# A Mamba scan loop: the decay factors move from PSUM to SBUF, and some waits go

## The chip, the cores and the metric

One Trainium2 chip, one core of it. The metric is the device time of one execution in microseconds. The engines are named as the profile names them: PE (TensorE matmul; PEld is its weight load), DVE (VectorE), ACT (ScalarE), POOL (GpSimd) and SP (SyncE, which issues the DMAs). SBUF is the core's working memory, PSUM the smaller memory that PE writes its products to.

## The reference

A decoder of four blocks on x of shape (4, 512, 128): each block adds a self-attention-like part, a cross-attention and a feed-forward part to x. Only the first part of block 3 (`l3_attn`, a Mamba layer) matters here. With E = 256 channels, N = 16 states and R = 64:

```
dbc = x @ x_proj_w ; dt_r, Bm, Cm = split(dbc, [R, R + N])
dt  = softplus(dt_r @ dt_proj_w + dt_proj_b)
A   = -exp(A_log)
# for each step t:
dA = exp(dt_t[..., None] * A)
h  = dA * h + dt_t[..., None] * B_t[:, None, :] * x_t[..., None]
y  = einsum('ben,bn->be', h, C_t)
# at the end:
y + x * D ; times sigmoid(gate) ; @ out_proj_w + out_proj_b + residual
```

## The kernel before

All of x stays in SBUF, and all weights are brought in by a few large DMAs well ahead of their use. The four rows of the batch are computed in two **lanes**: lane 0 does rows 0 and 2, lane 1 rows 1 and 3. Each lane has its own four PSUM banks (`ps(0)` to `ps(3)`, 128 x 512 f32 each), its own scratch area in SBUF and its own semaphores.

The order on each engine is fixed before the program is built. Each stage gives one generator per engine; a `yield` ends a piece. `plan` runs all pieces of both lanes through a small model of time (`Meter`, `Pool`: a price for each instruction by its width) and takes, again and again, the piece that could begin first. The order that comes out is the order in which the instructions are issued, so a piece never overtakes one ahead of it on the same engine, and a changed price or a changed `yield` can change the order of the pieces from there on.

In `l3_attn` the 256 channels lie as C = 2 chunks of 128 partitions, and time lies along the free axis. After the projections (lines 2353 to 2384 and 2494 to 2528) the loop over the 16 states n runs, for each chunk c (i = 2n + c):

- PE, line 2391: a matmul that spreads row n of B over the partitions, into `ps(0)`. Signal `b_in_psum`.
- ACT, line 2454: copies it to SBUF, `bn[:, n % 2]`. Signal `bn_ready`.
- ACT, line 2465: `dA = exp(dt * A)` for each chunk, written to `ps(c)`, so over B in bank 0 and over C in bank 1. Signal `da_ready`.
- POOL, line 2486: `u[:, i % 3] = dtx[:, c] * bn[:, n % 2]`, all in SBUF. Signal `u_ready`.
- DVE, line 2535: the scan `h = dA * h + u` along time, reads `ps(c)` and `u[:, i % 3]`. Signal `scanned`.
- PE, line 2401: spreads row n of C, into `ps(1)`, once both scans have read `ps(c)`. Signal `c_in_psum`.
- DVE, line 2544: `hc[:, c] = h[:, c] * ps(1)`. Signal `hc_ready`.
- PE, line 2397: adds `hc[:, c]` to the sum in `ps(2 + c)` by a matmul with the identity (f32). Signal `state_added`.

The waits that hold this together: a B matmul waits for the first scan of the state before (line 2390); the C matmul for both scans of its own (line 2400); the exponential of chunk 0 for the copy of B out of the bank, and that of chunk 1 for the multiplies of the state before (lines 2461 to 2464); a product `u` for the scan three back, which frees its buffer (line 2485).

After this stage each lane goes on to `l3_xattn` and `l3_ffn`.

Of the kernel before, what the change touches and what calls it, by code (L numbers as in the profile page):

```python
# [11 lines left out]
ALU = mybir.AluOpType  # L12
ACT = mybir.ActivationFunctionType
AX = mybir.AxisListType

P = 128
B = 4
T = 512
# [380 lines left out]
class Net:  # L399
# [33 lines left out]
    def sb(self, name, shape, dt=F32):  # L433
        at = self.take(int(np.prod(shape[1:])) * {F32: 4, BF16: 2, U8: 1}[dt])
        return self.nc.alloc_sbuf_tensor_at(name, shape, dt, offset=at)
# [1891 lines left out]
def l3_attn(net, ln, row, s, sb, enter):  # L2327
    w, ps, x = net.w, ln.bank, net.x[:, row, :, :]
    norm = ln.norm
    C, NS, R = A3_C, A3_N, A3_R  # L2330
# [9 lines left out]
    logs = sb("logs", [P, C, T])  # L2340
    dt = sb("dt", [P, C, T])
    bn = sb("bn", [P, 2, T])
    d = sb("d", [P, C, T])
    u = sb("u", [P, 3, T])
    h = sb("h", [P, C, T])
    hc = sb("hc", [P, C, T])
    z, e = sb("z", [P, C, T]), sgc
    dtx = xp[:, :, PAD:]
    hn = h[:, 0, :].rearrange("p (t d) -> p t d", t=NT)
    hT = hc[:, 0, :]  # L2350
# [4 lines left out]
    def tensor(pe):  # L2355
        enter(pe)
        yield from norm_tensor(ln, s, pe, ps(0), src=hn, tag="inner_")
        yield
        pe.wait_ge(*s.at("hT_ready", 1))
        for c in range(2 * C):  # L2360
            pe.matmul(ps(proj_bank[c]), w("a3_win", c * P, (c + 1) * P), hT, start=True, stop=True).then_inc(*s.up("proj_in_psum"))  # L2361

        pe.wait_ge(*s.at("pad_ready", 1))
        for c in range(C):
            yield
            pe.wait_ge(*s.at("xp_ready", c + 1))
            pe.wait_ge(*s.at("sigmoids_ready", c + 1))
            for j in range(A3_K):
                k = A3_K * c + j
                last = pe.matmul(ps(conv_bank[c]), w("a3_cw", k * P, (k + 1) * P), xp[:, c, j:j + T], start=(j == 0), stop=(j == A3_K - 1))  # L2370
            last.then_inc(*s.up("conv_in_psum"))
        for c in range(C):
            yield
            pe.wait_ge(*s.at("xs_ready", c + 1))
            pe.matmul(ps(1)[0:R, :], w("a3_wx", c * 160, c * 160 + R), xs[:, c, :], start=(c == 0), stop=(c == C - 1))
            last = pe.matmul(ps(2)[0:96, :], w("a3_wx", c * 160 + R, (c + 1) * 160), xs[:, c, :], start=(c == 0), stop=(c == C - 1))
        last.then_inc(*s.up("dbc_in_psum"))
        yield
        pe.wait_ge(*s.at("dbc_ready", 1))
        pe.wait_ge(*s.at("sigmoids_ready", C))  # L2380
        for c in range(C):
            pe.matmul(ps(dt_bank[c]), w("a3_wdt", c * P, (c + 1) * P), dbc[0:R, :], start=True, stop=True).then_inc(*s.up("dt_in_psum"))  # L2382
        yield
        pe.wait_ge(*s.at("parts_ready", 1))
        pe.wait_ge(*s.at("z_ready", C))
        for n in range(NS + 1):
            if n < NS:
                yield
                if n >= 1:
                    pe.wait_ge(*s.at("scanned", C * (n - 1) + 1))  # L2390
                pe.matmul(ps(0), net.w16("part16")[0:96, n:n + 1].to_broadcast([96, P]), parts[:, :], start=True, stop=True)\
                  .then_inc(*s.up("b_in_psum"))
            if n >= 1:
                for c in range(C):
                    yield
                    pe.wait_ge(*s.at("hc_ready", C * (n - 1) + c + 1))
                    pe.matmul(ps(2 + c), w("ident"), hc[:, c, :], start=(n == 1), stop=(n == NS)).then_inc(*s.up("state_added"))  # L2397
            if n < NS:
                yield
                pe.wait_ge(*s.at("scanned", C * (n + 1)))  # L2400
                pe.matmul(ps(1), net.w16("part16")[0:96, NS + n:NS + n + 1].to_broadcast([96, P]), parts[:, :], start=True, stop=True)\  # L2401
                  .then_inc(*s.up("c_in_psum"))
        yield from norm.tensor(pe, ps(1), norm.to_come)
        yield
        pe.wait_ge(*s.at("yT_ready", C))
        for t in range(NT):
            for c in range(C):
                last = pe.matmul(ps(0)[:, tile(t)], yT[:, c, tile(t)], w("a3_wout", c * D, (c + 1) * D),
                                 start=(c == 0), stop=(c == C - 1))
        last.then_inc(*s.up("y_in_psum"))  # L2410

    def scalar(act):
        enter(act)
        st = ln.act_steps
        yield
        act.wait_ge(*s.at("inner_normT_in_psum", 1))
        act.activation(hT, ps(0), ACT.Identity, bias=w("a3_b"), scale=w("a3_g")).then_inc(*s.up("hT_ready"))
        for c in range(C):
            yield
            act.wait_ge(*s.at("proj_in_psum", c + 1))  # L2420
            act.activation(xp[:, c, PAD:], ps(proj_bank[c]), ACT.Identity, bias=w("a3_bin", c, c + 1)).then_inc(*s.up("xp_ready"))
        for c in range(C):
            yield
            act.wait_ge(*s.at("proj_in_psum", C + c + 1))
            act.activation(sg[:, c, :], ps(proj_bank[C + c]), ACT.Sigmoid, bias=w("a3_bin", C + c, C + c + 1))\
               .then_inc(*s.up("sigmoids_ready"))
        for c in range(C):
            yield
            act.wait_ge(*s.at("conv_in_psum", c + 1))
            act.activation(sgc[:, c, :], ps(conv_bank[c]), ACT.Sigmoid, bias=w("a3_cb", c, c + 1)).then_inc(*s.up("conv_sigmoid"))  # L2430
        yield
        act.wait_ge(*s.at("dbc_in_psum", 1))
        act.activation(dbc[:, :], ps(1)[0:R, :], ACT.Copy).then_inc(*s.up("dbc_ready"))
        yield
        act.wait_ge(*s.at("dt_in_psum", C))
        for c in range(C):
            st.step(act.activation(e[:, c, :], ps(dt_bank[c]), ACT.Abs, bias=w("a3_bdt", c, c + 1)))
        for c in range(C):
            act.activation(z[:, c, :], ps(dt_bank[c]), ACT.Identity, bias=w("a3_bdt", c, c + 1)).then_inc(*s.up("z_ready"))
        st.wait()  # L2440

        act.preload_act_table_set("natural_log_exp_and_others")
        for c in range(C):
            act.activation(e[:, c, :], e[:, c, :], ACT.Exp, scale=-1.0).then_inc(*s.up("e_ready"))
        yield
        act.wait_ge(*s.at("e_ready", C))
        for c in range(C):
            act.activation(logs[:, c, :], e[:, c, :], ACT.Ln, bias=1.0).then_inc(*s.up("ln_ready"))
        for n in range(NS):
            yield  # L2450
            act.wait_ge(*s.at("b_in_psum", n + 1))
            if n >= 2:
                act.wait_ge(*s.at("u_ready", C * (n - 1)))
            act.activation(bn[:, n % 2, :], ps(0), ACT.Copy).then_inc(*s.up("bn_ready"))  # L2454
            for c in range(C):
                i = C * n + c
                yield
                if n == 0:
                    act.wait_ge(*s.at("dt_ready", c + 1))

                if c == 0:
                    act.wait_ge(*s.at("bn_ready", n + 1))
                elif n >= 1:
                    act.wait_ge(*s.at("hc_ready", C * n))
                act.activation(ps(c), dt[:, c, :], ACT.Exp, scale=net.a3[:, c, n:n + 1]).then_inc(*s.up("da_ready"))  # L2465
        yield from norm.scalar(act, ps(1), norm.to_come)

    def gpsimd(g):
# [19 lines left out]
    def vector(v):  # L2488
# [38 lines left out]
        for n in range(NS):  # L2527
            for c in range(C):
                i = C * n + c
                yield  # L2530
                v.wait_ge(*s.at("da_ready", i + 1))
                v.wait_ge(*s.at("u_ready", i + 1))
                if n >= 1:
                    v.wait_ge(*s.at("hc_ready", C * (n - 1) + c + 1))
                v.tensor_tensor_scan(h[:, c, :], ps(c), u[:, i % 3, :], 0.0, ALU.mult, ALU.add).then_inc(*s.up("scanned"))  # L2535
            yield
            v.wait_ge(*s.at("c_in_psum", n + 1))
            for c in range(C):
                i = C * n + c
                yield  # L2540
                v.wait_ge(*s.at("scanned", i + 1))
                if n >= 1:
                    v.wait_ge(*s.at("state_added", C * (n - 1) + c + 1))
                v.tensor_tensor(hc[:, c, :], h[:, c, :], ps(1), ALU.mult).then_inc(*s.up("hc_ready"))  # L2544
# [499 lines left out]
def width(ap):  # L3044
    return int(np.prod(ap.shape[1:]))
# [10 lines left out]
class Meter:  # L3056
# [41 lines left out]
        return self.work(0.2 + 0.0011 * width(out))  # L3098

    def tensor_tensor_scan(self, out, in0, in1, initial, op0, op1):  # L3100
        return self.work(0.2 + 0.002 * width(out))

    def tensor_reduce(self, out, in_, axis, op, apply_absolute_value=False):
        return self.work(0.16 + 0.00104 * width(in_))
# [212 lines left out]
```

## Time and profile before

| | |
|---|---|
| median of 3 runs | 2219.69 us (2219.15 to 2224.2) |
| the profiled execution | 2224.2 us, its span 2222.4 us |
| busy: PE, DVE, ACT, POOL | 1832.2, 1571.4, 1013.1, 576.0 us |
| mean granted clock of TensorE | 0.875 of full |

Busy time is that of one engine over the whole span, and engines overlap. All times in the rows are microseconds from the start of the span unless marked ns. A row with `x2` in the timeline is two neighbours shown as one; its time runs from the start of the first to the end of the last. The durations of neighbours on DVE overlap by some hundredths of a microsecond, so the cost of an instruction in an unbroken sequence is the distance of its start from the next start.

### The profile page before, as it was taken

What the parts mean: (1) busy time and instruction counts of PE and PEld (TensorE: products, weight loads), DVE (VectorE), ACT (ScalarE), POOL (GpSimd) and SP (SyncE); (2) the same over time, 40 slices, a digit from 0 to 9 for tenths busy, and PEclk for the clock granted to TensorE, in tenths of its full rate; (3) what the DMA queues carried; (4) which work ended last, traced back from release to release, by engine and by line L of the source; (5) the groups of instructions that cost most, each with busy time, mean ns of one, the idle gap of its engine ahead of it and who ended that gap; (6) DMA issues with size and microseconds to landing.
All of it is one profiled execution on the core that took longest, in us unless ns stands there. A gap on an engine that the chain in (4) does not pass through costs nothing. (4 is left out here: it accounts for less than half of the span.)

```text
span 2222.4 us, 31006 instructions
## 1 busy us (share of the span) xinstructions
PE 1832.2 (82%) x11250; PEld 1038.7 (47%) x11250; DVE 1571.4 (71%) x3582; ACT 1013.1 (46%) x1678; POOL 576.0 (26%) x564
## 2 busy tenths in 40 slices
PE   4778888888978988999999778777887787788873
PEld 2445463646455332367777556655642232233331
DVE  5665857667586969853545796887459978984666
ACT  1225546464644181843333445453155546526552
POOL 0001414233243010010000555552114634631000
PEclk8979999999999596899999888887587987999975
DMA  4001304031222000000000000000000000000000
GB/s 178 1 0 25 86 10 101 1 77 35 52 58 96 1 2 1 1 34 1 1 1 1 1 1 1 1 1 1 1 0 0 1 0 0 1 0 1 1 1 19
DMA packets 19223, 44.18 MB, mean 20 GB/s; under 512 B 5323, under 2 KB 7935, under 8 KB 18047
## 3 DMA queue, kind: packets, MB, share of 16 engines
q1 hardware_dynamic: 19071, 42.20, 6.7%
q8 instruction: 90, 1.47, 0.3%
q14 instruction: 62, 0.51, 0.1%
HBM read 17.02 MB, written 1.05 MB: 8 GB/s over the span
## 5 line engine op out<-in xcount | busy, mean ns | idle before, releaser
L605 POOL TENSOR_SCALAR lane_next_rstd<-lane_next_mv 128x4 f32<-128x4 f32 x48 | 11.8, 247 | 679.5 <-DVE lane_next_mv L582 679.5
L2397 PE MATMUL lane_banks<-l_attn_lane_hc,base 128*128 128x512 f32 x256 | 149.2, 692 | 41.9 <-DVE l_attn_lane_hc L2544 41.9
L2486 POOL TENSOR_TENSOR l_attn_lane_u<-l_attn_lane_xp,l_attn_lane_bn 128x512 f32<-128x512 f32 x128 | 140.5, 1117 | 133.2 <-ACT l_attn_lane_bn L2454 104.4
L2535 DVE TENSOR_TENSOR_SCAN l_attn_lane_h<-lane_banks,l_attn_lane_u 128x512 f32<-128x512 f32 x128 | 152.1, 1206 | 1.7 <-POOL l_attn_lane_u L2486 1.6
L1732 ACT ACTIVATE l_ffn_lane_hT<-lane_banks,weights 128x512 f32<-128x512 f32 x128 | 87.8, 687 | 141.6 <-PE lane_banks L1686 141.0
L1778 DVE SCALAR_TENSOR_TENSOR l_ffn_lane_eo<-lane_banks,l_ffn_lane_sel,l_ffn_lane_eo 128x128 f32<-128x128 f32 x224 | 62.9, 343 | 105.3 <-PE lane_banks L1708 104.7
L1530 ACT ACTIVATE l_attn_lane_ex<-lane_banks 128x512 f32<-128x512 f32 x160 | 84.2, 673 | 98.0 <-PE lane_banks L1444 97.3
L1708 PEld LDWEIGHTS lane_banks<-weights,l_ffn_lane_hT 128*128 128x128 f32 x1024 | 119.8, 192 | 16.0 <-issue 12.3
L1708 PE MATMUL lane_banks<-weights,l_ffn_lane_hT 128*128 128x128 f32 x1024 | 122.9, 277 | 0.8 <-DVE l_ffn_lane_eo L1778 0.8
L2465 ACT ACTIVATE lane_banks<-l_attn_lane_dt,a 128x512 f32<-128x512 f32 x128 | 88.1, 691 | 52.2 <-DVE l_attn_lane_hc L2544 46.3
L2058 POOL TENSOR_TENSOR l_attn_lane_qb<-l_attn_lane_qT,base 128x512 f32<-128x512 f32 x64 | 88.9, 1401 | 63.5 <-PE lane_banks L1946 52.2
L592 DVE TENSOR_SCALAR lane_rows<-x,lane_next_mv,lane_next_rstd 128x128 f32<-128x128 f32 x192 | 71.3, 440 | 46.6 <-POOL lane_next_rstd L606 46.2
L2397 PEld LDWEIGHTS lane_banks<-l_attn_lane_hc,base 128*128 128x128 f32 x256 | 45.6, 207 | 119.4 <-DVE l_attn_lane_hc L2544 104.9
L1590 DVE TENSOR_REDUCE l_attn_lane_mx<-lane_banks 128x2 f32<-128x768 f32 (+3 forms) x128 | 96.2, 814 | 2.9 <-PE lane_banks L1463 2.6
L1153 POOL TENSOR_TENSOR f_attn_lane_work<-f_attn_lane_work,f_attn_lane_rden 128x512 f32<-128x512 f32 x64 | 67.5, 1058 | 103.0 <-DVE f_attn_lane_rden L1194 103.0
L2544 DVE TENSOR_TENSOR l_attn_lane_hc<-l_attn_lane_h,lane_banks 128x512 f32<-128x512 f32 x128 | 82.7, 665 | 3.0 <-PE lane_banks L2401 2.6
L2702 ACT ACTIVATE l_xattn_lane_ex<-lane_banks 77x1024 f32<-77x1024 f32 x64 | 61.9, 1015 | 42.0 <-PE lane_banks L2634 42.0
L1138 ACT ACTIVATE f_attn_lane_work<-f_attn_lane_work 128x512 f32<-128x512 f32 x64 | 40.3, 629 | 86.9 <-DVE f_attn_lane_work L1203 86.9
L1007 PE MATMUL lane_banks<-f_attn_lane_hT,weights 128*128 128x512 f32 x128 | 66.4, 629 | 12.1 <-DVE f_attn_lane_work L1178 9.0
L2072 POOL TENSOR_TENSOR l_attn_lane_sc<-l_attn_lane_sc,l_attn_lane_wt 128x1024 f32<-128x1024 f32 (+2 forms) x48 | 58.5, 1245 | 60.3 <-DVE l_attn_lane_wt L2166 60.0
L1946 PEld LDWEIGHTS lane_banks<-l_attn_lane_kall,l_attn_lane_qb 128*128 128x128 f32 x512 | 71.8, 203 | 0.8
L1036 PE MATMUL lane_banks<-f_attn_lane_kT,f_attn_lane_qT 64*64 64x128 f32 (+1 forms) x1024 | 70.9, 282 | 0.0
(527 smaller groups left out, 4554.7 us busy)
## 6 DMA issues: line engine op xcount, KB each, us to landing
f_attn_lane_vb<-f_attn_lane_work SPq DMA_DIRECT2D x192, 64.0 KB, 2.0
weights<-packed SPq DMA_DIRECT2D x1, 4564.5 KB, 13.6
f_attn_lane_work<-f_attn_lane_work SPq DMA_DIRECT2D x64, 64.0 KB, 2.0
f_attn_lane_vb<-f_attn_lane_va SPq DMA_DIRECT2D x8, 512.0 KB, 4.6
f_attn_lane_vb<-f_attn_lane_va SPq DMA_DIRECT2D x8, 384.0 KB, 5.9
weights<-packed SPq DMA_DIRECT2D x1, 2320.0 KB, 8.0
weights<-packed SPq DMA_DIRECT2D x1, 2091.0 KB, 13.7
weights<-packed SPq DMA_DIRECT2D x1, 1263.0 KB, 5.5
```

Source lines behind the costliest of these rows:

```text
L592: v.tensor_scalar(m.xn[:, t, :], m.x[:, t, :], ln.next_mv[:, t, 0:1], ln.next_rstd[:, t:t + 1], ALU.subtract, ALU.mult).then_inc(m.normed, 1)
L1530: act.activation(ex[:, slot(j, i), :], turn((j, i)), ACT.Exp, scale=scale).then_inc(*s.up("exp_done"))
L1590: v.tensor_reduce(mx[:, j, t, 2 * b:2 * b + 2], banks(2 * b, 2)[:, :, 0:to], AX.X, ALU.max).then_inc(*s.up("row_max"))
L1708: last = pe.matmul(ps(2)[:, tile(t)], hT[:, n % 2, c, tile(t)], w("m1_w2", (2 * (e - 1) + c) * D, (2 * (e - 1) + c + 1) * D), start=(c == ...
L1732: act.activation(hT[:, n % 2, c, :], ps(c), ACT.Relu, bias=w("m1_b1", b, b + 1)).then_inc(*s.up("hidden_ready"))
L1946: last = pe.matmul(bank[:, g, :], qb[:, j % 2, tile(g)], kall[:, j, :], start=False, stop=(g == 3))
L2058: g_.tensor_tensor(qb[:, j % 2, :].rearrange("p (h q) -> p h q", h=A2_H), bc(qT[:, 32 * j:32 * j + 32], A2_H), w("headmask").rearrange("p ...
L2397: pe.matmul(ps(2 + c), w("ident"), hc[:, c, :], start=(n == 1), stop=(n == NS)).then_inc(*s.up("state_added"))
L2465: act.activation(ps(c), dt[:, c, :], ACT.Exp, scale=net.a3[:, c, n:n + 1]).then_inc(*s.up("da_ready"))
L2486: g.tensor_tensor(u[:, i % 3, :], dtx[:, c, :], bn[:, n % 2, :], ALU.mult).then_inc(*s.up("u_ready"))
L2535: v.tensor_tensor_scan(h[:, c, :], ps(c), u[:, i % 3, :], 0.0, ALU.mult, ALU.add).then_inc(*s.up("scanned"))
L2544: v.tensor_tensor(hc[:, c, :], h[:, c, :], ps(1), ALU.mult).then_inc(*s.up("hc_ready"))
```

## The change

The decay factors `dA` get three buffers of their own in SBUF, `da[:, i % 3]`, and no longer lie in PSUM. The scan reads both its inputs from SBUF. An exponential now waits only for the scan three back, a B matmul for the copy of the B before, and the C matmul is issued in one piece with the second identity matmul of the state before, with no wait of its own. The buffer `d` of the preamble shares the place of `da`. The planner's price of a scan goes from 0.2 + 0.002 to 0.2 + 0.0025 us per element of width.

```diff
-    d = sb("d", [P, C, T])
+    da = sb("da", [P, 3, T])
...
-    z, e = sb("z", [P, C, T]), sgc
+    z, e, d = sb("z", [P, C, T]), sgc, da
...
                 if n >= 1:
-                    pe.wait_ge(*s.at("scanned", C * (n - 1) + 1))
+                    pe.wait_ge(*s.at("bn_ready", n))
                 pe.matmul(ps(0), net.w16("part16")[0:96, n:n + 1].to_broadcast([96, P]), parts[:, :], start=True, stop=True)\
                   .then_inc(*s.up("b_in_psum"))
...
             if n < NS:
-                yield
-                pe.wait_ge(*s.at("scanned", C * (n + 1)))
                 pe.matmul(ps(1), net.w16("part16")[0:96, NS + n:NS + n + 1].to_broadcast([96, P]), parts[:, :], start=True, stop=True)\
                   .then_inc(*s.up("c_in_psum"))
...
                 if n == 0:
                     act.wait_ge(*s.at("dt_ready", c + 1))
-
-                if c == 0:
-                    act.wait_ge(*s.at("bn_ready", n + 1))
-                elif n >= 1:
-                    act.wait_ge(*s.at("hc_ready", C * n))
-                act.activation(ps(c), dt[:, c, :], ACT.Exp, scale=net.a3[:, c, n:n + 1]).then_inc(*s.up("da_ready"))
+                if i >= 3:
+                    act.wait_ge(*s.at("scanned", i - 2))
+                act.activation(da[:, i % 3, :], dt[:, c, :], ACT.Exp, scale=net.a3[:, c, n:n + 1]).then_inc(*s.up("da_ready"))
...
-                v.tensor_tensor_scan(h[:, c, :], ps(c), u[:, i % 3, :], 0.0, ALU.mult, ALU.add).then_inc(*s.up("scanned"))
+                v.tensor_tensor_scan(h[:, c, :], da[:, i % 3, :], u[:, i % 3, :], 0.0, ALU.mult, ALU.add).then_inc(*s.up("scanned"))
...
     def tensor_tensor_scan(self, out, in0, in1, initial, op0, op1):
-        return self.work(0.2 + 0.002 * width(out))
+        return self.work(0.2 + 0.0025 * width(out))
```

## Rows read from the trace of the kernel before

**Rows 1.** Busy time of each engine in stretches of the last block: us, engines, PEclk, DMA share, GB/s.

```profile
1652.00:1699.00 47.00, 36.17 (x63) 11.51 (x62) 38.11 (x48) 30.39 (x41) 18.10 (x16) 0.72 0.00 0
1699.00:1781.00 82.00, 65.48 (x146) 18.73 (x145) 81.98 (x97) 44.80 (x70) 49.27 (x47) 0.99 0.00 1
1826.00:1873.00 47.00, 36.21 (x63) 11.49 (x63) 37.83 (x50) 31.32 (x43) 15.15 (x13) 0.72 0.00 0
1873.00:1955.00 82.00, 65.44 (x148) 18.70 (x147) 81.98 (x98) 44.68 (x71) 49.28 (x47) 0.99 0.00 1
```

**Rows 2.** Groups of instructions, 1699 to 1781: busy us, mean ns | idle before, releaser.

```profile
L2535 DVE TENSOR_TENSOR_SCAN l_attn_lane_h<-lane_banks,l_attn_lane_u 128x512 f32<-128x512 f32 x47 | 55.7, 1205 | 0.0
L2397 PE MATMUL lane_banks<-l_attn_lane_hc,base 128*128 128x512 f32 x99 | 53.0, 640 | 16.3 <-DVE l_attn_lane_hc L2544 16.3
L2486 POOL TENSOR_TENSOR l_attn_lane_u<-l_attn_lane_xp,l_attn_lane_bn 128x512 f32<-128x512 f32 x47 | 50.3, 1092 | 34.2 <-ACT l_attn_lane_bn L2454 34.2
L2465 ACT ACTIVATE lane_banks<-l_attn_lane_dt,a 128x512 f32<-128x512 f32 x47 | 32.4, 691 | 20.7 <-DVE l_attn_lane_hc L2544 19.9
L2544 DVE TENSOR_TENSOR l_attn_lane_hc<-l_attn_lane_h,lane_banks 128x512 f32<-128x512 f32 x49 | 31.4, 661 | 0.0
```

**Rows 3.** Timeline of DVE, one round: start, us, instruction.

```profile
1719.99 2.33 DVE L2535 TENSOR_TENSOR_SCAN l_attn_lane_h<-lane_banks,l_attn_lane_u 128x512 f32<-128x512 f32 x2
1722.24 0.66 DVE L2544 TENSOR_TENSOR l_attn_lane_hc<-l_attn_lane_h,lane_banks 128x512 f32<-128x512 f32 x1
1722.82 1.21 DVE L2535 TENSOR_TENSOR_SCAN l_attn_lane_h<-lane_banks,l_attn_lane_u 128x512 f32<-128x512 f32 x1
1723.95 1.25 DVE L2544 TENSOR_TENSOR l_attn_lane_hc<-l_attn_lane_h,lane_banks 128x512 f32<-128x512 f32 x2
1725.13 1.21 DVE L2535 TENSOR_TENSOR_SCAN l_attn_lane_h<-lane_banks,l_attn_lane_u 128x512 f32<-128x512 f32 x1
1726.26 0.65 DVE L2544 TENSOR_TENSOR l_attn_lane_hc<-l_attn_lane_h,lane_banks 128x512 f32<-128x512 f32 x1
1726.84 1.21 DVE L2535 TENSOR_TENSOR_SCAN l_attn_lane_h<-lane_banks,l_attn_lane_u 128x512 f32<-128x512 f32 x1
```

**Rows 4.** Waits of DVE, 1652 to 1987: us in total, times, longest.

```profile
DVE l_attn_lane_hc L2544 <- PE lane_banks L2401: 2.6, 5, 0.9
```

**Rows 5.** Timeline of DVE and POOL, 1656 to 1659.5.

```profile
1656.80 0.69 DVE L2526 TENSOR_TENSOR l_attn_lane_xp<-l_attn_lane_dt,l_attn_lane_xs 128x512 f32<-128x512 f32 x1
1657.41 0.68 DVE L2519 TENSOR_TENSOR l_attn_lane_logs<-l_attn_lane_logs,l_attn_lane_d 128x512 f32<-128x512 f32 x1
1658.12 1.46 DVE L2522 SCALAR_TENSOR_TENSOR l_attn_lane_dt<-l_attn_lane_z,l_attn_lane_logs 128x512 f32<-128x512 f32 x1
...
1657.63 1.41 POOL L2486 TENSOR_TENSOR l_attn_lane_u<-l_attn_lane_xp,l_attn_lane_bn 128x512 f32<-128x512 f32 x1 [2.79 <-DVE l_attn_lane_xp L2526]
```

**Rows 6.** Timeline of DVE and POOL, 1779 to 1783.5.

```profile
1781.40 1.48 DVE L2550 TENSOR_TENSOR l_attn_lane_logs<-l_attn_lane_logs,l_attn_lane_sg 128x512 f32<-128x512 f32 x1
...
1780.20 2.14 POOL L2486 TENSOR_TENSOR l_attn_lane_u<-l_attn_lane_xp,l_attn_lane_bn 128x512 f32<-128x512 f32 x2 [4.18 <-ACT l_attn_lane_bn L2454]
```

**Rows 7.** One line of ACT: duration ns min/median/max.

```profile
L2444 ACT ACTIVATE l_attn_lane_sgc<-l_attn_lane_sgc x8: 612/621/630, 1648.3 to 1851.8; 128x512 f32<-128x512 f32 x8
```

**Rows 8.** Timeline of PE, 1684 to 1698, and 1717.81.

```profile
1687.56 3.78 PE L2397 MATMUL lane_banks<-l_attn_lane_hc,base 128*128 128x512 f32 x4 [0.35 <-DVE l_attn_lane_hc L2544]
1696.44 0.64 PE L2401 MATMUL lane_banks<-l_attn_lane_parts,weights 96*128 96x512 bf16 x1
1696.87 0.64 PE L2391 MATMUL lane_banks<-l_attn_lane_parts,weights 96*128 96x512 bf16 x1
...
1717.81 1.98 PE L2397 MATMUL lane_banks<-l_attn_lane_hc,base 128*128 128x512 f32 x4
```

**Rows 9.** Busy time of PE in two stretches: us, busy, PEclk, DMA share, GB/s.

```profile
1682.00:1699.00 17.00, 12.35 (x16) 0.50 0.00 0
2125.00:2135.00 10.00, 6.60 (x52) 1.00 0.00 0
```

## The prediction

> **What bounds the kernel now.** I read the busy time by stretch first, because the share of DVE over the whole span says nothing about this loop. The loop runs twice (rows 0 and 1 of the batch, then rows 2 and 3), and each time has three parts: lane 0 alone in it while lane 1 is in its preamble (1652 to 1699), both lanes in it (1699 to 1781), lane 1 alone at its end (from 1781). In the middle part DVE is busy 81.98 of 82 us, and the same again in 1873 to 1955, while PE, ACT and POOL have room: 65.5, 44.8 and 49.3 us of 82 [rows 1]. So DVE sets the pace there, with nothing between its instructions; while lane 0 is alone it is busy 38.1 of 47 us.
>
> Next the groups of that stretch: DVE does only scans (47, 1205 ns) and multiplies (49, 661 ns), with no idle ahead of either. All the waits that the change takes away belong to other engines: ACT's exponentials stand 19.9 us for the multiplies of line 2544, and POOL 34.2 us for the copy of B [rows 2]. None of that reaches DVE.
>
> Then one round in the timeline, that is one state n of each lane, four scans and four multiplies. From the first scan at 1719.99 to the same one a round later at 1726.84 are 6.85 us [rows 3]. The distance of starts gives what an instruction costs: a scan 1.13 (1722.82 to 1723.95), one multiply 0.57 to 0.58 (1722.24 to 1722.82), two 1.18 (1723.95 to 1725.13). 4 x 1.13 + 0.58 + 1.18 + 0.58 is 6.86. The order of the round: scan, scan, multiply, scan, two multiplies, scan, multiply. The two stretches of 82 us hold 164 / 6.85 = 23.9 rounds, 96 of the 128 scans (4 batch rows x 16 states x 2 chunks).
>
> **The change part by part.**
>
> *The waits that go.* The exponentials, the B matmul and the C matmul can come earlier. In the middle part that is worth nothing: DVE is busy all the time and stays the cover. Outside it the profile shows one wait of DVE that goes, from 1652 to 1987 in both passes, the multiply waiting for the C matmul, 2.6 us in 5 waits [rows 4]. The C matmul also no longer stands behind pieces of the other lane that are put ahead of it; I allow another 0.4. Together -3. Bounds: 0, and -6 if each of the waits had a second one behind it.
>
> *ACT writes `dA` to SBUF.* An exponential from SBUF to SBUF is 621 ns in the preamble [rows 7], against 691 ns into PSUM [rows 2]. ACT idles 37 us of 82 [rows 1], so 0. The wait for the scan three back has two scans' time in hand.
>
> *The scan reads `dA` from SBUF.* This is the edit that touches the bound. The trace has no scan with both inputs in SBUF, but it has other DVE instructions with two SBUF inputs beside POOL's products, and they don't run at the same time. A product of POOL is 1.09 us undisturbed [rows 2]. One that began at 1657.63, inside the DVE instruction of line 2519 (1657.41, ends 1658.09), ended at 1659.04: 0.95 after that DVE instruction ended. And the DVE instruction of line 2522, begun at 1658.12 inside that product, took 1.46 us where its neighbours take 0.69, and ended at 1659.58: 0.54 after the product [rows 5]. Again at 1781: the instruction of line 2550 (1.48 us, ends 1782.88) ends 0.54 after a pair of products that ends at 1782.34 [rows 6]. So each waits until the other has finished, in turns. The multiplies of line 2544, with one input in PSUM, take 0.65 to 0.66 us beside the same products and pay nothing [rows 3]; nor does the scan as it is.
>
> The Trainium skill says this too (SBUF — State Buffer, "Who interferes with whom"): a DVE instruction with two SBUF inputs contends with a GpSimd instruction that reads SBUF, and whoever is first holds the shared port for the whole instruction. By this rule taken to the letter nothing overlaps at the handover (a round of 8.80, worked out from rows below); the trace agrees that they exclude each other, and shows a handover a little shorter than the two durations.
>
> The price, from those rows. A scan costs 1.13 where a two-SBUF instruction costs 0.61 (1656.80 to 1657.41), so a held scan ends 0.54 + (1.13 - 0.61) = 1.06 after the product. With a product held by each scan in turn, one scan's end to the next scan's end is 0.95 + 1.06 = 2.01 us, unless DVE has more than 0.95 us of multiplies between. In three of the four gaps of the round it has 0 or 0.58, so these cost 2.01 each; in the gap with two multiplies (1.18) the product ends under them, and it costs 1.18 + 1.13 = 2.31. The round: 3 x 2.01 + 2.31 = 8.34 us, against 6.85: +1.49, or 0.37 a scan. Times 23.9 rounds: +35.6 us.
>
> Bounds. Below: 0, if a scan, which takes an input pair in 1.13 / 0.58 = two times the time of a multiply, lets the products in between. Above: no overlap at the handover, 4 scans at 1.13 and 4 products at 1.07 (2.14 for two [rows 6]) one after the other, 8.80 a round, +1.95, times 23.9 = +46.6. I take the handover as the rows show it, since it is the same to 0.01 us in two places with different lines.
>
> *The other 32 scans.* They lie mostly where DVE is idle 9 of 47 us and POOL has fewer products in the way (18.1 and 15.2 us busy of 47) [rows 1]. All held alike would be 32 x 0.37 = +12; none, 0. I take half: +6.
>
> *Who waits behind.* In a round of 8.34 us POOL needs 4 products, most of them held: at about 2.0 us each it is nearly full, but it may run up to three ahead, and B is copied two states ahead, so it should not starve the scans. PE has 65.5 us of work per 12 rounds, which now take 100 us.
>
> *The planner.* Nothing ahead of `l3_attn` can change its order, since the pieces are placed in order of time. From there the dearer scan and the missing `yield` may move pieces; I put that at 0 with 4 either way.
>
> The Trainium skill also has a rule that speaks for the change: VectorE: DVE Perf Modes ("The TRN2 errata — SBUF-src ops pay a fixed extra latency per instruction") gives a fixed 58 cycles for SBUF to SBUF and 120 from PSUM, at 0.96 GHz, so by that page a scan would become 0.065 us cheaper, an estimate of -8 for 128 scans. The trace does not agree: an instruction with two SBUF inputs costs 0.61 us in an unbroken sequence, one with an input in PSUM 0.58 [rows 3, 5].
>
> **Sum.** +35.6 + 6 - 3 = +38.6. The profiled execution took 2224.2 us (span 2222.4), so the same execution would be 2262.8. It is the slowest of the three runs shown, 4.5 us over their median; against the median 2219.7 the sum gives 2258.3, and I predict **2258 us**.
>
> **Rivals.**
>
> *The clock.* With rounds of 8.34 us PE is busy 65.5 / 100 = 65% instead of 80%. Where it was busy 12.35 of 17 us just ahead of the loop, the granted clock was 0.50, that is 1.2 GHz; yet it held 1.00 at 6.60 of 10 near the end [rows 9]. At 1.2 GHz two identity matmuls take 3.78 us instead of 1.98, and the short B and C matmuls start 0.43 apart [rows 8], so a round needs 2 x 3.78 + 4 x 0.43 = 9.3 us, and PE becomes the bound. The loop as it is kept 0.99 with PE waiting 16.3 us of 82 for DVE [rows 1, 2], so I expect a fall in stretches at most: all of it would be (9.3 - 6.85) x 23.9 = +58.6, with +3 for the rest 2281; half of it 2270. 15%.
>
> *The scan isn't held* (the other side). If at half pace it shares with POOL, the middle part stays at 6.85 a round and only the -3 is left: 2217, no change that can be told. For it: no scan of this kind is in the trace. Against: all other two-input forms were held, a multiply and a two-step form alike. It decides if the round stays under 6.9. 9%.
>
> *No overlap at the handover*: round 8.80, 46.6 + 6 - 3 = +49.6: 2269. For it: a product that is released only by a scan's end can't have begun its setup. Against: both places in [rows 5, 6]. 12%. The page on SBUF of the Trainium skill, read strictly, is this case.
>
> *The scan gets cheaper*, by not reading PSUM, and isn't held. By the nearest rows it would cost what the two-SBUF form differs from the multiply, +0.03; for a gain that can be told, (6.7 - 3) / 128 = 0.03 a scan the other way is needed, and twice that gives 2219.7 - 3 - 7.7 = 2209. 4%. The Trainium skill's rule on the fixed latency, above, is this case.
>
> **How the numbers follow.** The forecast, held by turns, has 60%, with its own range 2245 to 2269 (the 32 scans at 0 or +12, the planner, the waits). 2240 to 2280 adds the clock and the full handover, and leaves out the two cases without a hold and the sum of both costs: 84% in it. To tell a change from none takes about 0.3%, 6.7 us: slower 87% (60 + 15 + 12), the same 8%, faster 5%.
>
> **What would show it.** In the profile after: the scans of line 2535 (`h<-da,u`) with a mean of 1.5 to 1.6 us in the middle part and a minimum near 1.2; the products of line 2486 at 1.5 to 2.1 us instead of 1.09; multiplies still at 0.66; rounds of 8.3 to 8.4; each middle part about 100 us instead of 82; what is behind the loop as long as before; the exponentials at 0.62. If the scans stay at 1.21 the hold is wrong. If PEclk in the middle is 0.5 to 0.8 and DVE waits for PE, it is the clock. What would make the whole wrong is an order of pieces in which the products fall under the multiplies.

## The result and the profile after

| | before | changed |
|---|---|---|
| median | 2221.24 us (4 runs, 2219.15 to 2224.2) | 2261.73 us (4 runs, 2258.79 to 2263.94) |
| ratio to before | | 1.0178, 95% interval 1.0165 to 1.0192 |
| profiled execution, its span | 2224.2, 2222.4 us | 2266.29, 2264.5 us |

The change costs 40 us, 1.8%. The forecast was 2258 us. The busy time by stretch, cut at the same events as [rows 1] (until lane 1 is in the loop, both lanes in it), shows where:

```profile
1652.00:1693.00 41.00, 30.94 (x60) 10.38 (x58) 35.12 (x43) 29.92 (x41) 17.35 (x13) 0.79 0.00 0
1693.00:1792.00 99.00, 65.67 (x132) 25.61 (x132) 98.45 (x93) 37.76 (x64) 70.11 (x46) 0.78 0.00 1
1846.00:1888.00 42.00, 31.94 (x60) 10.74 (x60) 35.33 (x47) 31.05 (x44) 15.11 (x12) 0.78 0.00 0
1888.00:1987.00 99.00, 65.48 (x133) 25.78 (x133) 98.59 (x92) 37.76 (x64) 70.00 (x46) 0.78 0.00 0
```

The middle part is 99 us where it was 82, twice, and DVE is still busy through it (98.45 of 99). PE is busy for 65.7 us as before (65.5), at a granted clock of 0.78 instead of 0.99. The groups of the first middle part, to be set against [rows 2]:

```profile
L2530 DVE TENSOR_TENSOR_SCAN l_attn_lane_h<-l_attn_lane_da,l_attn_lane_u 128x512 f32<-128x512 f32 x48 | 74.4, 1606 | 0.5 <-PE lane_banks L2399 0.5
L2481 POOL TENSOR_TENSOR l_attn_lane_u<-l_attn_lane_xp,l_attn_lane_bn 128x512 f32<-128x512 f32 x46 | 71.2, 1582 | 25.2 <-ACT l_attn_lane_bn L2452 25.2
L2397 PE MATMUL lane_banks<-l_attn_lane_hc,base 128*128 128x512 f32 x89 | 59.0, 778 | 33.3 <-DVE l_attn_lane_hc L2539 33.2
L2460 ACT ACTIVATE l_attn_lane_da<-l_attn_lane_dt,a 128x512 f32<-128x512 f32 x43 | 28.4, 714 | 1.7 <-DVE l_attn_lane_h L2530 1.7
L2539 DVE TENSOR_TENSOR l_attn_lane_hc<-l_attn_lane_h,lane_banks 128x512 f32<-128x512 f32 x45 | 27.6, 670 | 0.0
L2452 ACT ACTIVATE l_attn_lane_bn<-lane_banks 128x512 f32<-128x512 f32 x21 | 12.3, 592 | 51.3 <-PE lane_banks L2391 51.3
```

The scan went from 1205 to 1606 ns in the mean and POOL's product from 1092 to 1582, while the multiply, whose one input still comes from PSUM, stayed at 670 (661). The exponential became 23 ns longer (714), not shorter. DVE's own waits in the loop are nearly gone. Of the 2.6 us for the C matmul [rows 4] 1.0 is left (line 2399 is the C matmul here), now recorded ahead of a scan:

```profile
DVE l_attn_lane_h L2530 <- PE lane_banks L2399: 1.0, 2, 0.5
DVE l_attn_lane_h L2530 <- ACT l_attn_lane_da L2460: 0.3, 2, 0.2
```

So none of the loss is idle time of DVE: it lies inside the scans. All 128 scans, before and changed (the busy time counts overlaps of neighbours once, so the means are compared):

```profile
L2535 DVE TENSOR_TENSOR_SCAN l_attn_lane_h<-lane_banks,l_attn_lane_u 128x512 f32<-128x512 f32 x128 | 152.1, 1206 | 1.7 <-POOL l_attn_lane_u L2486 1.6
L2530 DVE TENSOR_TENSOR_SCAN l_attn_lane_h<-l_attn_lane_da,l_attn_lane_u 128x512 f32<-128x512 f32 x128 | 191.6, 1541 | 1.4 <-PE lane_banks L2399 1.0 <-ACT l_attn_lane_da L2460 0.3
```

That is 128 x (1.541 - 1.206) = +42.9 us, in an execution whose span is 42.1 longer. About 96 of them lie in the middle parts and have 96 x (1.606 - 1.205) = +38.5; the other 32 have the rest, about +4.4. The timeline shows how. DVE first, then POOL (a row with `x4` is four neighbours):

```profile
1752.15 2.45 DVE L2539 TENSOR_TENSOR l_attn_lane_hc<-l_attn_lane_h,lane_banks 128x512 f32<-128x512 f32 x4
1754.52 4.56 DVE L2530 TENSOR_TENSOR_SCAN l_attn_lane_h<-l_attn_lane_da,l_attn_lane_u 128x512 f32<-128x512 f32 x4
1759.00 2.45 DVE L2539 TENSOR_TENSOR l_attn_lane_hc<-l_attn_lane_h,lane_banks 128x512 f32<-128x512 f32 x4
1761.37 7.91 DVE L2530 TENSOR_TENSOR_SCAN l_attn_lane_h<-l_attn_lane_da,l_attn_lane_u 128x512 f32<-128x512 f32 x4
1769.20 2.45 DVE L2539 TENSOR_TENSOR l_attn_lane_hc<-l_attn_lane_h,lane_banks 128x512 f32<-128x512 f32 x4
1771.57 1.21 DVE L2530 TENSOR_TENSOR_SCAN l_attn_lane_h<-l_attn_lane_da,l_attn_lane_u 128x512 f32<-128x512 f32 x1
...
1751.10 3.06 POOL L2481 TENSOR_TENSOR l_attn_lane_u<-l_attn_lane_xp,l_attn_lane_bn 128x512 f32<-128x512 f32 x2
1759.10 12.11 POOL L2481 TENSOR_TENSOR l_attn_lane_u<-l_attn_lane_xp,l_attn_lane_bn 128x512 f32<-128x512 f32 x8 [4.94 <-ACT l_attn_lane_bn L2452]
```

The round is not that of [rows 3]. The planner has put four scans and then four multiplies, and two rounds repeat as one pattern: 1754.52 to 1771.57 is 17.05 us, 8.53 a round where it was 6.85. The first four scans cost 4.48 us (1754.52 to 1759.00), 1.12 each, as if nothing had changed. The next four cost 7.83 (1761.37 to 1769.20), 1.96 each: one product of POOL fits in ahead of every one of them. The rows also show why the first four are free. POOL ends a pair at 1754.16, then stands still for 4.94 us until 1759.10, because it waits for the copy of B. The copy waits for PE:

```profile
ACT l_attn_lane_bn L2452 <- PE lane_banks L2391: 135.8, 34, 10.0
POOL l_attn_lane_u L2481 <- ACT l_attn_lane_bn L2452: 107.0, 23, 7.4
```

and PE has the B matmul (line 2391) of the next state behind identity matmuls, which here run at the lower clock (3.78 us for two, as the first row of [rows 8]) and which wait for DVE's block of multiplies (from 1752.15): the first of them begins at 1752.86, when the first multiply is done:

```profile
1752.86 3.78 PE L2397 MATMUL lane_banks<-l_attn_lane_hc,base 128*128 128x512 f32 x4 [5.60 <-DVE l_attn_lane_hc L2539]
1756.43 0.63 PE L2399 MATMUL lane_banks<-l_attn_lane_parts,weights 96*128 96x512 bf16 x1
1756.86 1.31 PE L2397 MATMUL lane_banks<-l_attn_lane_hc,base 128*128 128x512 f32 x2
1758.01 0.38 PE L2391 MATMUL lane_banks<-l_attn_lane_parts,weights 96*128 96x512 bf16 x1
```

### The profile page after: what moved, and what is told of

The parts are those of the page before. It is cut to its first block and busy times, and to the rows that moved or that the text cites. A ratio compares the mean times of both kernels' runs of the same rounds, so it can differ in the third digit from the quotient of the medians.

```text
span 2264.5 us, 31026 instructions
## 1 busy us (share of the span) xinstructions
PE 1835.5 (81%) x11246; PEld 1057.8 (47%) x11250; DVE 1616.6 (71%) x3582; ACT 1004.9 (44%) x1678; POOL 626.0 (28%) x564
## 5 line engine op out<-in xcount | busy, mean ns | idle before, releaser
L2397 PE MATMUL lane_banks<-l_attn_lane_hc,base 128*128 128x512 f32 x256 | 167.4, 768 | 85.5 <-DVE l_attn_lane_hc L2539 85.2
L2481 POOL TENSOR_TENSOR l_attn_lane_u<-l_attn_lane_xp,l_attn_lane_bn 128x512 f32<-128x512 f32 x128 | 188.3, 1501 | 123.6 <-ACT l_attn_lane_bn L2452 107.0
L2530 DVE TENSOR_TENSOR_SCAN l_attn_lane_h<-l_attn_lane_da,l_attn_lane_u 128x512 f32<-128x512 f32 x128 | 191.6, 1541 | 1.4 <-PE lane_banks L2399 1.0
L2397 PEld LDWEIGHTS lane_banks<-l_attn_lane_hc,base 128*128 128x128 f32 x256 | 57.6, 241 | 159.0 <-DVE l_attn_lane_hc L2539 123.5
L2452 ACT ACTIVATE l_attn_lane_bn<-lane_banks 128x512 f32<-128x512 f32 x64 | 37.6, 591 | 142.6 <-PE lane_banks L2391 135.8
L2460 ACT ACTIVATE l_attn_lane_da<-l_attn_lane_dt,a 128x512 f32<-128x512 f32 x128 | 85.3, 714 | 10.2 <-DVE l_attn_lane_dt L2517 6.7
L2697 ACT ACTIVATE l_xattn_lane_ex<-lane_banks 77x1024 f32<-77x1024 f32 x64 | 61.9, 1016 | 42.9 <-PE lane_banks L2629 42.9
L1138 ACT ACTIVATE f_attn_lane_work<-f_attn_lane_work 128x512 f32<-128x512 f32 x64 | 40.3, 629 | 89.7 <-DVE f_attn_lane_work L1203 89.7
```

Of the source, the lines that this page charges most:

```text
L2460: act.activation(da[:, i % 3, :], dt[:, c, :], ACT.Exp, scale=net.a3[:, c, n:n + 1]).then_inc(*s.up("da_ready"))
L2481: g.tensor_tensor(u[:, i % 3, :], dtx[:, c, :], bn[:, n % 2, :], ALU.mult).then_inc(*s.up("u_ready"))
L2530: v.tensor_tensor_scan(h[:, c, :], da[:, i % 3, :], u[:, i % 3, :], 0.0, ALU.mult, ALU.add).then_inc(*s.up("scanned"))
L2697: act.activation(ex[:, half, 2 * e:2 * e + 2, :], banks(2 * e, 2)[0:S2, :, :], ACT.Exp, scale=scale).then_inc(*s.up("exp_done"))
```

## The experiments

All are set against runs of the kernel before on the same chip. The change has three parts, the operand, the waits and the planner's price; this is what their combinations gave:

| operand of the scan | waits | price | ratio to before | interval |
|---|---|---|---|---|
| PSUM | old | new | 1.0078 | 1.0061 to 1.0094 |
| SBUF | old | old | 1.0218 | 1.0198 to 1.0238 |
| SBUF | old | new | 1.0299 | 1.0276 to 1.0322 |
| SBUF | new | old | 1.0178 | 1.0147 to 1.0210 |
| SBUF | new | new (the change) | 1.0178 | 1.0165 to 1.0192 |

The new waits with `dA` in PSUM weren't tried: `dA` lies in the banks of B and C there, and the old waits are what keeps them apart.

### The SBUF operand alone

```diff
     d = sb("d", [P, C, T])
+    da = d
...
-                act.activation(ps(c), dt[:, c, :], ACT.Exp, scale=net.a3[:, c, n:n + 1]).then_inc(*s.up("da_ready"))
+                act.activation(da[:, c, :], dt[:, c, :], ACT.Exp, scale=net.a3[:, c, n:n + 1]).then_inc(*s.up("da_ready"))
...
-                v.tensor_tensor_scan(h[:, c, :], ps(c), u[:, i % 3, :], 0.0, ALU.mult, ALU.add).then_inc(*s.up("scanned"))
+                v.tensor_tensor_scan(h[:, c, :], da[:, c, :], u[:, i % 3, :], 0.0, ALU.mult, ALU.add).then_inc(*s.up("scanned"))
```

> The kernel before with one thing changed: the exponentials write to two SBUF buffers instead of PSUM and the scan reads them there; all waits, all prices and so the order on every engine stay as before (scan, scan, multiply, scan, two multiplies, scan, multiply). Theory 'held by turns': scan and product of POOL exclude each other, so the round goes from 6.85 to 8.34 us, mean scan in the middle part near 1.58 us, total +36 to +45 us over the kernel before, 2257 to 2266. Rival 'the order': the loss of the changed kernel comes from its new order (four scans, four multiplies) and the later B copies; then this one costs under +15. Rival 'no overlap at the handover': round 8.80, about +50.

Measured: 2267.95 us, 1.0218 (1.0198 to 1.0238), +48 us; a little over what was expected. The 128 scans, at 1521 ns in the mean, have 40.3 of it; the rest is not in the scans. The order of [rows 3] is kept, so this is the round that the prediction worked out:

```profile
1731.62 1.21 DVE L2536 TENSOR_TENSOR_SCAN l_attn_lane_h<-l_attn_lane_d,l_attn_lane_u 128x512 f32<-128x512 f32 x1
1732.75 0.66 DVE L2545 TENSOR_TENSOR l_attn_lane_hc<-l_attn_lane_h,lane_banks 128x512 f32<-128x512 f32 x1
1733.33 3.44 DVE L2536 TENSOR_TENSOR_SCAN l_attn_lane_h<-l_attn_lane_d,l_attn_lane_u 128x512 f32<-128x512 f32 x2
1736.69 0.65 DVE L2545 TENSOR_TENSOR l_attn_lane_hc<-l_attn_lane_h,lane_banks 128x512 f32<-128x512 f32 x1
1737.27 1.46 DVE L2536 TENSOR_TENSOR_SCAN l_attn_lane_h<-l_attn_lane_d,l_attn_lane_u 128x512 f32<-128x512 f32 x1
1738.66 1.25 DVE L2545 TENSOR_TENSOR l_attn_lane_hc<-l_attn_lane_h,lane_banks 128x512 f32<-128x512 f32 x2
1739.84 1.21 DVE L2536 TENSOR_TENSOR_SCAN l_attn_lane_h<-l_attn_lane_d,l_attn_lane_u 128x512 f32<-128x512 f32 x1
```

From 1731.62 to the same scan at 1739.84 are 8.22 us; eleven rounds in a row take 92.5 us, 8.41 each, where the prediction had 8.34. The scans are no longer alike, and differ as the gaps of the prediction do: the one behind two multiplies is free (1.13 us to the next start, 1731.62 to 1732.75); of the two that follow one multiply, each pays for the part of a product that the multiply doesn't cover (1.39, 1737.27 to 1738.66, where 2.01 - 0.58 = 1.43 was worked out); the one with no multiply ahead of it pays for a whole one (3.36 for the pair in the row of 3.44 us, 1733.33 to 1736.69, where 1.43 + 2.01 was worked out). In the mean over the middle part:

```profile
L2536 DVE TENSOR_TENSOR_SCAN l_attn_lane_h<-l_attn_lane_d,l_attn_lane_u 128x512 f32<-128x512 f32 x40 | 61.7, 1561 | 0.0
```

The operand alone costs more than the whole change. The rival "the order" is out as the cause of the loss.

### The changed kernel with a narrow product of POOL

```diff
-                g.tensor_tensor(u[:, i % 3, :], dtx[:, c, :], bn[:, n % 2, :], ALU.mult).then_inc(*s.up("u_ready"))
+                k = T if i < 3 else 60
+                g.tensor_tensor(u[:, i % 3, 0:k], dtx[:, c, 0:k], bn[:, n % 2, 0:k], ALU.mult).then_inc(*s.up("u_ready"))
```

> The changed kernel, with POOL's product computed over 60 of 512 columns from the fourth on (the rest of u keeps old values, so this part of the work is left out); its price in the planner is kept, so the order is that of the changed kernel. Theory 'held': what holds a scan is POOL reading SBUF, so nearly all scans fall back to 1.19 to 1.25 us (a short product can still hold one by 0.2 to 0.3) and the time to 2218 to 2228. Rival 'a scan with two SBUF inputs is slower in itself': scans stay at 1.5 us and the time at 2255 to 2262. Rival 'the order': time stays near 2255 with scans at 1.2 and DVE idle.

Measured: 2214.69 us, 0.9973 (0.9963 to 0.9982). All of the loss is gone, with the operand still in SBUF and the order of the changed kernel; it is even a little faster than the 2218 us that were expected at least. A round of four scans and four multiplies is 6.85 us again (1741.36 to 1748.21), in the order of the changed kernel:

```profile
1741.36 4.56 DVE L2531 TENSOR_TENSOR_SCAN l_attn_lane_h<-l_attn_lane_da,l_attn_lane_u 128x512 f32<-128x512 f32 x4
1745.84 2.45 DVE L2540 TENSOR_TENSOR l_attn_lane_hc<-l_attn_lane_h,lane_banks 128x512 f32<-128x512 f32 x4
1748.21 4.61 DVE L2531 TENSOR_TENSOR_SCAN l_attn_lane_h<-l_attn_lane_da,l_attn_lane_u 128x512 f32<-128x512 f32 x4
```

A scan with both inputs in SBUF is no slower in itself: 4.48 / 4 (1741.36 to 1745.84) = 1.12 against 1.13 from PSUM [rows 3]. The first middle part takes 82 us again, with a granted clock of 0.84:

```profile
1693.00:1775.00 82.00, 63.15 (x136) 24.05 (x135) 82.00 (x95) 39.47 (x67) 26.39 (x46) 0.84 0.00 1
```

The narrow product shortens what POOL reads from SBUF and what it writes there alike; which of the two holds a scan no run separates.

### The kernel before with the narrow product (control)

The same edit in the kernel before.

> Control for the narrow product: the kernel before with the same narrow product (the rest of u left out as well) and the same order as before. All theories: DVE is busy without a gap there and never waits for POOL, so no change, within 4 us of 2221. If it gets faster by more, POOL was in DVE's way before too.

Measured: 2214.06 us, 0.9986 (0.9971 to 1.0001): no difference that can be told, with an interval that reaches to -6 us (the median is 5.8 us under that of the kernel before on this chip, 2219.82, more than the 4 that were allowed, but the ten runs reach from 2211.72 to 2222.97). POOL's work was at most a few us in the way before, and not in that of the scans: their mean is 1208 ns here and was 1206. The run above (0.9973) is 0.0013 under this control and the intervals overlap, so without the hold the changed kernel is as fast as the one before, not clearly faster. Set against the changed kernel, the hold costs 1.0178 - 0.9973 = 0.0205 or 45 us, and 42 us when the 0.0014 of this control are taken off: what the scans show, 42.9.

### Half the width, in the kernel with the SBUF operand alone

The edit of the first run, and the product over 260 columns.

> As the run with only the SBUF operand (before's waits and order), but POOL's product over 260 of 512 columns from the fourth on (the rest of u is left out), about 0.64 us instead of 1.09. Theory 'held by turns': a product then ends 0.95 - 0.44 = 0.50 us after the scan, so the gap with no multiply costs 1.57, those with one 1.71, that with two 2.31: a round of 7.3 us, +0.45 x 24 = +11, with the other scans 2230 to 2238. Rival 'a fixed cost of the second SBUF input': the loss does not depend on the product's length, 2255 or more.

Measured: 2241.57 us, 1.0087 (1.0070 to 1.0103), +19 us, where 512 columns cost +48. The loss goes with the length of the product, which rules out a fixed cost. It is more than worked out (+11, or 2238 at most): eleven rounds take 7.7 us each, not 7.3. Most of this is in the scans, held for 0.18 us in the mean (1387 against 1205), 0.73 a round where 0.45 was worked out; DVE also waits for the C matmul, 1.0 us of 82:

```profile
L2537 DVE TENSOR_TENSOR_SCAN l_attn_lane_h<-l_attn_lane_d,l_attn_lane_u 128x512 f32<-128x512 f32 x43 | 58.9, 1387 | 0.0
L2488 POOL TENSOR_TENSOR l_attn_lane_u<-l_attn_lane_xp,l_attn_lane_bn 128x260 f32<-128x260 f32 x43 | 39.2, 931 | 42.7 <-ACT l_attn_lane_bn L2455 42.7
L2546 DVE TENSOR_TENSOR l_attn_lane_hc<-l_attn_lane_h,lane_banks 128x512 f32<-128x512 f32 x44 | 28.5, 661 | 1.2 <-PE lane_banks L2402 1.0
```

### The price and the waits

Three runs fill the table above: the kernel before with the new price alone, the changed kernel with the old price, and the SBUF operand with the new price and the old waits. The edit of the price:

```diff
-        return self.work(0.2 + 0.002 * width(out))
+        return self.work(0.2 + 0.0025 * width(out))
```

> The kernel before with only the planner's price of a scan raised to the new one; the order on DVE in the middle part becomes scan, scan, multiply, multiply. Theory 'held': DVE has no gap there in either order, so the time stays within 5 us of 2221. Rival 'the order': the new price alone costs 10 us or more.

> The changed kernel with the planner's old price for a scan (0.2 + 0.002 instead of 0.0025 per element); all else as in the changed kernel. The order on DVE in the middle part becomes the old one (scan, scan, multiply, scan, two multiplies, scan, multiply). Theory 'held by turns': the total hold depends little on the order, round 8.3 to 8.5 us, time 2255 to 2265. Rival 'the order': with the old order back the time falls by 10 us or more, to 2250 or less.

> The kernel before with the SBUF operand and the new price, but all the old waits (order scan, scan, multiply, multiply in the middle part). With this the four parts are complete. Theory: the hold costs +36 to +45 as in the run with the SBUF operand alone, and the new price under the old waits costs its +17 on top at the edges of the loop, so 2268 to 2285, and the new waits are worth 10 to 20 us under the new price. Rival: under the hold the order at the edges doesn't matter, 2262 to 2270.

Measured: 2239.52 us (1.0078), 2258.98 us (1.0178) and 2286.91 us (1.0299). The first was a surprise: a number that only the planner reads costs 17 us. In the middle part (1699 to 1781) it does next to nothing, as expected (DVE idle 1.3 us of 82, scans at 1203):

```profile
L2535 DVE TENSOR_TENSOR_SCAN l_attn_lane_h<-lane_banks,l_attn_lane_u 128x512 f32<-128x512 f32 x45 | 52.4, 1203 | 0.0
L2544 DVE TENSOR_TENSOR l_attn_lane_hc<-l_attn_lane_h,lane_banks 128x512 f32<-128x512 f32 x47 | 29.6, 668 | 1.3 <-PE lane_banks L2401 1.3
```

The loss is at the edges of the loop: the last scan begins 16 us later than before (at 1992.9, before at 1976.7), in an order of pieces that leaves DVE waiting for the C matmul for 11.2 us in 8 waits, against the 2.6 of [rows 4]; that is 8.6 of the 17. The second run, the changed kernel with the old price, has the old order on DVE again and rounds of 8.6 us, a little over the 8.5 expected. The third came out 2 us over its range.

Read across the table: the operand costs 1.0218 under the old price and 1.0299 / 1.0078 = 1.0219 under the new one, +48 us both times. The price costs 17 us under the old waits and nothing that can be told under the new (1.0178 both times). The new waits give back 1.0178 / 1.0299, 25 to 27 us, under the new price, and 1.0178 / 1.0218, about 9 us, under the old, where the intervals just overlap. In times, the change is the sum: +48, +17, -25.

That the times add up does not make them costs of one cause each. The scans of the operand alone, and of the operand with the new price under the old waits:

```profile
L2536 DVE TENSOR_TENSOR_SCAN l_attn_lane_h<-l_attn_lane_d,l_attn_lane_u 128x512 f32<-128x512 f32 x128 | 192.3, 1521 | 3.3 <-POOL l_attn_lane_u L2487 3.1
L2536 DVE TENSOR_TENSOR_SCAN l_attn_lane_h<-l_attn_lane_d,l_attn_lane_u 128x512 f32<-128x512 f32 x128 | 205.1, 1634 | 5.5 <-ACT l_attn_lane_d L2466 3.5 <-POOL l_attn_lane_u L2487 2.0
```

With the new price as well they are held for 128 x (1.634 - 1.521) = 14.5 us longer, and eleven rounds of the first middle part take 9.29 us each (1700.18 to 1802.42), where the operand alone has 8.41 and the changed kernel 8.43 (1702.73 to 1795.49; the pattern above has 8.53). So there the new price costs its 18 us mostly in the steady part, because other scans are held, and not at the edges as expected; that it costs about the same with and without the hold is a coincidence. In the same way most of the 25 us that the new waits give back come from the steady part (9.29 to 8.43 over 24 rounds is about 21), although the waits that were changed are waits of ACT and PE.

### The clock

```diff
+                for _ in range(0 if isinstance(pe, Meter) else 3):
+                    pe.matmul(ps(0), net.w16("part16")[0:96, n:n + 1].to_broadcast([96, P]), parts[:, :], start=True, stop=True)
                 pe.matmul(ps(0), net.w16("part16")[0:96, n:n + 1].to_broadcast([96, P]), parts[:, :], start=True, stop=True)\
                   .then_inc(*s.up("b_in_psum"))
```

> The changed kernel with three more copies of each B matmul (same result; order on all engines as in the changed kernel), to keep PE busier: about 8 us more PE work per 12 rounds at the high clock. Theory 'held': DVE never waits for PE, so the clock costs nothing: 2256 to 2266, with the granted clock in the middle part up from 0.78. If B comes sooner, more scans may be held, a few us slower at most. Rival 'the clock': the lower clock is part of the loss, and the time falls by 8 us or more.

Measured: 2265.39 us, 1.0191 (1.0174 to 1.0208). The granted clock in the middle parts rose from 0.78 to 0.87 and 0.84, and the time did not fall:

```profile
1693.00:1792.00 99.00, 75.01 (x196) 30.38 (x195) 97.67 (x91) 38.72 (x64) 65.33 (x44) 0.87 0.00 0
1888.00:1987.00 99.00, 73.44 (x189) 30.13 (x189) 97.53 (x89) 40.67 (x67) 66.48 (x45) 0.84 0.00 0
```

So the lower clock is not shown to cost anything, as far as it could be raised here; and in the run with the narrow product it was 0.84 in the middle part with none of the loss left. The 3.7 us more lie in the scans, which are held a little longer (1577 ns in the mean against 1541, 4.6 us over 128), as the expectation allowed; the intervals of the two overlap.

### A lighter DVE: multiplies on POOL

DVE is the bound and POOL isn't, so these start from the kernel before and give POOL some multiplies, from a copy of C in SBUF. The core of it (`away` holds for every second state, or for all but the last; `product` gives the signal of whoever did the multiply):

```diff
+                act.activation(cn[:, :], ps(1), ACT.Copy).then_inc(*s.up("cn_ready"))
...
+                g.tensor_tensor(hc[:, 1, :], h[:, 1, :], cn[:, :], ALU.mult).then_inc(*s.up("pool_product"))
...
-            for c in range(C):
+            for c in range(1 if away[n] else C):
```

> From the kernel before (dA in PSUM): in every second state the multiply of chunk 1 goes to POOL; ACT copies C to SBUF for it. Per round DVE then has 4 scans and on average 3 multiplies, 6.27 us instead of 6.85, and POOL 5 products, 5.4 us. Theory: DVE is the bound and its scan, with one PSUM input, is not held by POOL's larger load, so about -0.5 x 24 = -8 to -14 us, 2207 to 2213. Rival: the longer chain (C, copy, POOL, identity matmul) leaves DVE waiting, and it is the same or slower.

> From the kernel before: every second multiply of chunk 1 on POOL as in the run before this one, but the identity matmul that takes POOL's product is put behind the next C matmul, so that C no longer stands behind POOL. Theory: DVE's waits for C (16.8 us) go and the quarter of the multiplies (16 us of DVE) shows: 2208 to 2216. Rival: another link of the chain (copy of C behind the multiply of chunk 0) is late, 2219 to 2227.

> The same with every multiply of chunk 1 on POOL but the last. DVE would need 5.7 us a round, POOL six products, 6.5 to 7.1. Theory: POOL becomes the bound, about as long as before or a little shorter, 2210 to 2225; and POOL's products of scan and multiply don't hold the scans (mean 1.21), since these read PSUM. Rival 'any larger load of POOL holds DVE': scans over 1.3 us.

Measured: 2225.82 us (1.0016, 1.0006 to 1.0026), 2234.25 us (1.0060, 1.0043 to 1.0076) and 2256.5 us (1.0154, 1.0135 to 1.0174). None is faster, and none came out in the range of its theory; the second and third are 7 and 31 us above the highest time that was expected at all. In the first, DVE did 28 multiplies less (16 us) and spent as much waiting for C:

```profile
DVE l_attn_lane_hc L2570 <- PE lane_banks L2410: 16.8, 16, 2.6
```

The later identity matmul did shorten that wait (9.6 us), but then DVE waited for POOL's products, and it got slower. With every multiply of chunk 1 but the last on POOL, DVE waits 28.3 us for them. What these runs do show is the hold from its other side. In the last one POOL is busy 69 of 80 us in the middle part (1700 to 1780), with both inputs of every product in SBUF, and the scans, with `dA` in PSUM, still take 1217 ns:

```profile
L2565 DVE TENSOR_TENSOR_SCAN l_attn_lane_h<-lane_banks,l_attn_lane_u 128x512 f32<-128x512 f32 x43 | 51.8, 1217 | 11.6 <-POOL l_attn_lane_hc L2516 11.3 <-POOL l_attn_lane_u L2509 0.2
L2509 POOL TENSOR_TENSOR l_attn_lane_u<-l_attn_lane_xp,l_attn_lane_bn 128x512 f32<-128x512 f32 x43 | 46.1, 1092 | 10.9 <-ACT l_attn_lane_bn L2475 10.9
L2516 POOL TENSOR_TENSOR l_attn_lane_hc<-l_attn_lane_h,l_attn_lane_cn 128x512 f32<-128x512 f32 x22 | 27.9, 1266 | 0.0
```

So it is not POOL's load that holds a scan, but the two SBUF inputs of the scan beside it.

## Why the forecast held, and where it did not

**The hold: right in kind and in size.** The step said that a scan with two SBUF inputs and a product of POOL take turns. The narrow product, which takes all of the loss away, and the 2.04 us scans show it. The handover was worked out as 2.01 us from scan to scan and measures 1.96; the run with the operand alone, in the order that the step assumed, has its scans held one by one as worked out, a round of 8.22 where nothing else comes between and 8.41 in the mean, against 8.34. In the changed kernel the middle part was put at +35.6 and is +38.5 in the scans, the other 32 scans at +6 and are about +4.4: 42.9 where 41.6 was forecast.

**Who is held: not foreseen, and here the size is luck.** The forecast took the order of [rows 3] on. The planner made it four scans and then four multiplies, POOL stands still beside every other block of scans, and so four scans of eight cost 1.96 and four 1.12. No step of the forecast gives this pattern; that it comes to 8.53 a round, near 8.34, is luck. With the same operand and another order of pieces it was 9.29.

**The planner and the waits are the steps that failed by themselves.** The planner was given 0 with 4 either way. The new price alone is worth 17 us under the old waits. The waits were put at -3, from the one wait of DVE that they remove, with -6 as the bound; by the table they are worth about -9 under the old price and -25 under the new. In the change the two nearly cancel: by the table they leave -8 (1.0178 against 1.0218), and with the narrow product in both kernels -3 (0.9973 against 0.9986), within the noise in that case. So the total came within 4 us of the median because the hold was sized well, and because a price and waits that were each mis-sized met; the second is luck.

**The exponential** was put at 0.62 us, from the one of line 2444 [rows 7]; it takes 0.714. ACT idles more than half of the middle part, so this costs nothing.

**The rivals.** The clock: it fell as that rival said (0.78), PE stayed off the path (DVE waited 1.0 us for it in the scans), and raising the clock gave nothing. No overlap at the handover: the rows show a scan and a product in turn at 1.96 us, 0.2 less than the two one after the other (1.12 and 1.07), and a round of 8.80 was met neither here (8.53) nor with the operand alone (8.41). (The 8.80 leaves out that two multiplies, 1.18, are longer than a product; with them it is 3 x 2.20 + 2.31 = 8.91.) By the Trainium skill's rule on the shared port (SBUF — State Buffer, "Who interferes with whom") a DVE instruction with two SBUF inputs and a GpSimd instruction that reads SBUF exclude each other, and this case's traces agree: 2.04 us for a scan beside a product, 1.21 without. The scan isn't held: refuted. The scan gets cheaper: 1.12 against 1.13 us when nothing holds it, a hundredth; the 0.065 us estimated from the Trainium skill's rule on the fixed latency (VectorE: DVE Perf Modes, "The TRN2 errata — SBUF-src ops pay a fixed extra latency per instruction") is not seen in this back-to-back sequence.

**Left open.** Why the order of pieces at the edges costs 17 us under the old waits wasn't taken apart piece by piece, and neither was the 0.4 us a round that half the width costs above its sum. No run tells whether POOL's reads or its writes hold the scan, or which of the new waits decides who is held.

## What to carry to other kernels

Before an operand of DVE moves from PSUM to SBUF, count the SBUF inputs that its instruction then has and look what POOL does at that time: two SBUF inputs beside POOL's products, which have their inputs in SBUF as well, cost a wait for the product here, and a wait of this kind shows as a longer instruction, not as idle time. Waits that end on engines off the bound were worth nothing in the steady part as long as nothing held the scans; with the hold, these waits and the order of pieces decide which scans are held (8.4 to 9.3 us a round). Where a planner sets the order, a changed price is a change of its own: run it alone.

## What had not been expected of the hardware

An exponential with a scale per partition takes 714 to 722 ns from SBUF to SBUF (128 x 512 f32), against 691 into PSUM, and 621 for the one of line 2444 with a constant scale; that the scale makes the difference is a guess. A held product of POOL takes up to 2.02 us instead of 1.09, so the hold is paid on both sides, and it is hidden on POOL's.
